# Key and query halves stacked over 128 partitions, and a batch's state in column groups, in an attention and expert kernel

## The chip, the cores and the metric

The kernel runs on 1 core of one Trainium2 chip. The metric is the device time of one execution in microseconds (us). Three executions of the kernel before took 168.05, 169.76 and 167.07 us.

## What is computed

The input x is 8 batches of 256 tokens of 128 values, all float32. Two layers follow each other, each with a residual add:

```
x = x + xattn(layernorm(x), ctx, ctx, igate_w, igate_b, fgate_w, fgate_b, norm_w)
x = x + ffn(layernorm(x), shared_up, shared_down, routed_up, routed_down, router_w)

# xattn, 8 heads of 16:
ig, fg = [q, k, v] @ igate_w.T + igate_b, [q, k, v] @ fgate_w.T + fgate_b
F      = cumsum(log_sigmoid(fg));   log_D = F[s] - F[t] + ig[t]  for t <= s, else -inf
D      = exp(log_D - rowmax(log_D)); C = (q k^T / 4) * D
h      = C @ v / (max(|rowsum(C)|, exp(-rowmax)) + 1e-6)
out    = layernorm over the 16 values of a head, times norm_w

# ffn: 2 shared and 16 routed experts of width 64, the top 4 of a softmax weigh the routed ones
out    = sum over experts of gate * (gelu(x @ up.T) @ down.T)
```

Here k and v are both the context, which is a kernel input.

## The kernel before, in words

One program for all five engines, written by hand: each engine has its own list of instructions in a fixed order, tied together with semaphores. An instruction that waits holds back all that stands behind it in its engine's list.

The work goes by slots, numbered v. Slots 0 to 15 are the attention: a **unit** is four heads of one batch, so a batch has two units and a pair of batches (PAIRS = 4) four. Slots 16 to 51 are 36 chunks of 128 expert rows by 512 tokens, nine for each pair, and three slots close them. Inside slot v an engine works on units v - 1, v and v + 1 at once. In the list of TensorE for slot v stand `exponents(v + 1)` (the exponent of D in `pE`, eight matmuls on fp32r operands, L866 and L870), for even v `make_state(v // 2)` (L899), for odd v the transposes `turn_heads` (L937), in every fourth slot `gates` (L829, L834), then `heads(v - 1)` (L919, L921, L924) and `products(v + 1)` (L889, the product of keys and queries in `pQK`). Then ScalarE takes the exponential (`decay`, L619), GpSimd sets the part above the diagonal to zero (`causal`, L449), and VectorE multiplies by the product (`weigh`, L1211) into C, which `heads` reads.

- `products` multiplies in float32, two heads' rows (32 partitions) at a time. `keys` holds the context twice, once with the odd heads' rows at zero and once with the even heads', loaded by 32 small DMAs. A float32 matmul shows as two records of TensorE, so the eight of a unit are 16.
- The first tile of 128 tokens acts on the second one of a batch through a state, a matrix over 128 context columns and 8 heads x 32 values: `weigh_values` (L1202) scales the values, `make_state` multiplies, `mask_state` (L1218) takes what a head doesn't own to zero, and L921 applies it.
- For each pair, `first_stats`, `first_shift`, `first_rstd` and `first_norm` normalise x, `turn_queries` transposes it into `pS`, `take_queries` scales it into `qT`, `gates` computes both gates from it, `gate_rows` on VectorE runs the scans, `turn_rows` and `read_rows` (L1188) bring the factors to token order.
- GpSimd further copies the values (`values`, L433), finishes the attention of a batch (`finish`, L458 to L468) and computes low halves of weights and of x (L493, L499). VectorE also does `normalizers`, `centre_heads` and `head_variance` (L1230 to L1259).
- The queue of SyncE issues the loads, in the order x, context columns, context rows, keys for pair 0 and 1, then the expert weights, then pairs 2 and 3. GpSimd issues no DMA. In slots 28 to 35 SyncE also spreads gate rows over partitions, from HBM.
- Ahead of the slots stand warm-up matmuls (WARM_UP, WARM_GATES) and the work of unit 0.

## Time and profile before

| | |
|---|---|
| the three executions | 168.05, 169.76, 167.07 us |
| the profiled execution | 166.88 us, of which 165.2 us are its span |
| TensorE / VectorE / ScalarE / GpSimd busy | 146.9 / 112.1 / 108.2 / 103.0 us |
| attention slots, from the first D to the first expert product | about 17 to 98 us of the span |
| expert slots and close | about 98 to 165 us |

The profile is of one execution. PE is TensorE's matmuls, PEld its weight loads, DVE VectorE, ACT ScalarE, POOL GpSimd and SP SyncE; L889 is line 889 of the kernel. Busy time is the union of an engine's instructions, so matmuls that overlap count once, and it counts no DMA issue and no wait. The granted clock of TensorE, 1.00 where it is at its full 2.4 GHz, stands in the rows by stretch below.

### The profile page before, as it was taken

To read this page: it belongs to the slowest core of one execution; us is meant where nothing else is said; L and a number is where in the kernel's file an instruction comes from. 1 tells how busy PE (TensorE), PEld (TensorE's weight loads), DVE (VectorE), ACT (ScalarE), POOL (GpSimd) and SP (SyncE) were. 2 spreads that over 40 slices of the span, in tenths; PEclk is the share of its full clock that TensorE was granted. 3 is DMA by queue.
4 is the path that set the end of the run, shared out by engine and by line. 5 is a ranking of instruction groups with operands and counts; after the bars stand their busy time and mean duration, and the time that the engine had idled before them with its cause. 6 is when DMAs were issued, how large, how long until landed. Compare 5 with 4: busy or idle time off the path is not lost.

```text
span 165.2 us, 3468 instructions
## 1 busy us (share of the span) xinstructions
PE 146.9 (89%) x1145; PEld 106.6 (65%) x1145; DVE 112.1 (68%) x334; ACT 108.2 (65%) x228; POOL 103.0 (62%) x106
## 2 busy tenths in 40 slices
PE   6778789899998899999969969969959999999991
PEld 2244577677767677677747646557847888887830
DVE  2569278988899979797799988632289354553701
ACT  3263828495767778796654587287988887877801
POOL 8706662222560908749999298659756897987910
PEclk9999999999999999999999999999999999999999
DMA  5978990000000000000000000000000993994202
GB/s 152 288 195 274 275 250 12 0 6 0 4 0 0 4 0 0 4 2 0 4 2 4 2 0 0 2 0 0 4 0 20 248 223 92 235 228 119 63 1 64
DMA packets 10864, 11.47 MB, mean 69 GB/s; under 512 B 1200, under 2 KB 7360, under 8 KB 10848
## 3 DMA queue, kind: packets, MB, share of 16 engines
q1 hardware_dynamic: 10608, 10.69, 25.3%
q10 hardware_dynamic: 240, 0.57, 1.2%
q8 instruction: 9, 0.15, 0.4%
q14 instruction: 7, 0.06, 0.1%
HBM read 10.14 MB, written 1.11 MB: 68 GB/s over the span
## 4 chain that ended last, share of the span: by engine, by line
PE 48%; DVE 24%; POOL 8%; issue 7%; ACT 5%; DMA 4%; ACTq 1%; DVEq 0%; POOLq 0%
PE pQK L889 4%; DMA spread<-consts 4%; DVE C L1211 3%; PE pE L1005 3%; PE pE L1006 2%; PE pE L866 2%; PE pE L1007 2%; PE pT L1033 2%; PE pT L1035 2%; PE pT L1034 2%; PE pH L1033 2%; DVE Mrow L1169 2%; DVE vw L1202 2%; PE pH L1035 2%; PE pH L1034 2%
## 5 line engine op out<-in xcount | busy, mean ns | idle before, releaser
L449 POOL TENSOR_SCALAR_AFFINE_SELECT D<-D 128x1024 f32<-128x1024 f32 x16 | 18.1, 1129 | 26.7 <-ACT D L619 26.7
L1211 DVE TENSOR_TENSOR C<-pQK,D 128x1024 f32<-128x1024 f32 x16 | 19.4, 1213 | 6.2 <-POOL D L449 3.8
L706 ACT ACTIVATE sel<-spares 128x512 fp32r<-128x512 f32 x29 | 18.2, 627 | 4.3 <-PE pH L1035 2.4
L619 ACT ACTIVATE D<-pE 128x1024 f32<-128x1024 f32 x16 | 16.3, 1016 | 6.8 <-PE pE L870 6.7
L889 PE MATMUL pQK<-qT,keys 32*128 32x128 f32 x256 | 18.6, 282 | 1.3 <-DVE C L1211 0.7
L1348 DVE TENSOR_TENSOR spares<-pQK,spares 128x512 f32<-128x512 f32 x16 | 10.9, 684 | 12.2 <-ACT spares L696 8.0
L889 PEld LDWEIGHTS pQK<-qT,keys 32*128 32x128 f32 x256 | 15.7, 186 | 4.9 <-issue 4.9
L504 POOL TENSOR_TENSOR Mst<-spares,sel 128x512 fp32r<-128x512 f32 x10 | 13.0, 1305 | 5.7 <-ACT sel L706 5.7
L504 POOL TENSOR_TENSOR Gst<-spares,sel 128x512 fp32r<-128x512 f32 x10 | 12.9, 1294 | 3.1 <-ACT sel L706 2.8
L866 PE MATMUL pE<-sel,Gst 128*128 128x256 f32 x64 | 11.8, 306 | 2.7 <-DVE Gst L1173 2.1
L866 PEld LDWEIGHTS pE<-sel,Gst 128*128 128x128 f32 x64 | 8.6, 188 | 5.2 <-DVE Gst L1173 3.6
L504 POOL TENSOR_TENSOR sel<-spares,sel 128x512 fp32r<-128x512 f32 x9 | 11.6, 1293 | 0.1
L626 ACT ACTIVATE hT<-pH 128x256 f32<-128x256 f32 x16 | 6.1, 378 | 7.7 <-PE pH L924 7.7
L1005 PE MATMUL pE<-x2hi,up_hi 128*128 128x512 f32 x24 | 10.7, 445 | 0.0
L870 PE MATMUL pE<-Mst,sel 128*128 128x256 f32 x64 | 10.3, 282 | 0.0
L650 ACT ACTIVATE x2hat<-x_sb,shift,rstd 128x128 f32<-128x128 f32 x16 | 6.8, 484 | 4.6 <-DVE shift L1279 4.6
L1348 DVE TENSOR_TENSOR spares<-pQK,keys 128x512 f32<-128x512 f32 x8 | 5.5, 690 | 6.0 <-ACT pQK L696 6.0
L1007 PE MATMUL pE<-x2hi,up_lo 128*128 128x512 f32 x24 | 9.5, 394 | 0.0
L1006 PE MATMUL pE<-x2lo,up_hi 128*128 128x512 f32 x24 | 9.5, 394 | 0.0
L870 PEld LDWEIGHTS pE<-Mst,sel 128*128 128x128 f32 x64 | 8.7, 188 | 0.0
L493 POOL TENSOR_TENSOR x2lo<-x2T,x2hi 128x512 fp32r<-128x512 f32 x4 | 5.1, 1276 | 4.8 <-ACT x2hi L662 4.8
L921 PE MATMUL pH<-qdec,state 128*128 128x128 f32 x32 | 7.8, 326 | 0.0
(201 smaller groups left out, 397.3 us busy)
## 6 DMA issues: line engine op xcount, KB each, us to landing
keys<-gate_rows_hbm SPq DMA_DIRECT2D x8, 256.0 KB, 5.5
x_sb<-x SPq DMA_DIRECT2D x4, 256.0 KB, 5.1
ctxT<-ctx_cols SPq DMA_DIRECT2D x4, 256.0 KB, 4.9
ctx_sb<-ctx_rows SPq DMA_DIRECT2D x4, 256.0 KB, 5.3
keys<-ctx_cols SPq DMA_DIRECT2D x32, 32.0 KB, 3.7
D<-gate_rows_hbm SPq DMA_DIRECT2D x4, 256.0 KB, 4.3
C<-gate_rows_hbm SPq DMA_DIRECT2D x4, 256.0 KB, 7.1
out<-spares SPq DMA_DIRECT2D x3, 256.0 KB, 5.8
```

What stands on the lines that cost most here:

```text
L449: nc.gpsimd.affine_select(out=d, in_=d, pattern=[[0, UHEADS * TILES], [1, P]], compare_op=ALU.is_ge, fill=0.0, base=0, channel_multiplier= ...
L504: nc.gpsimd.tensor_tensor(gact_lo[n % 3], gact[n % 4], gact_hi[n % 3].bitcast(F32), ALU.subtract).then_inc(gact_lo_ready, 1)
L619: nc.scalar.activation(D[:, u % 2, :, :, :].rearrange("p h k s -> p (h k s)"), pE[:, :, :, :].rearrange("p h k s -> p (h k s)"), ACT.Exp). ...
L706: nc.scalar.activation(gact_hi[n % 3], gact[n % 4], ACT.Copy).then_inc(gact_hi_ready, 1)
L866: nc.tensor.matmul(pE[:, 2 * half:2 * half + 2, k, :], Gst[:, i % 2, k * P:(k + 1) * P], sel[:, r:r + 2, :], start=(k == 0), stop=False, s ...
L870: last = nc.tensor.matmul(pE[:, j, :, :], sel[:, bb * HEADS + q * UHEADS + j, :], Mst[:, i % 2, :], start=False, stop=True, skip_group_che ...
L889: last = nc.tensor.matmul(pQK[:, 2 * group + e, k, :], keys[rows, e, a + k * P:a + (k + 1) * P], qT[rows, i % 2, t:t + P], start=True, sto ...
L1005: nc.tensor.matmul(up_bank(n), up_hi[:, w], x2hi[:, t], start=True, stop=False)
L1006: nc.tensor.matmul(up_bank(n), up_hi[:, w], x2lo[:, t], start=False, stop=False)
L1007: nc.tensor.matmul(up_bank(n), up_lo[:, w], x2hi[:, t], start=False, stop=True).then_inc(up_in_psum, 1)
L1211: nc.vector.tensor_tensor(C[:, u % 2, :, :, :].rearrange(flat), pQK[:, :, :, :].rearrange(flat), D[:, u % 2, :, :, :].rearrange(flat), ALU ...
L1348: nc.vector.tensor_tensor(gact[n % 4], spread_bank(n), other, ALU.mult).then_inc(gact_ready, 1)
```

## The change

It has four parts.

1. For pairs 1 to 3 the float32 product of keys and queries becomes an fp32r one. ScalarE rounds keys and queries to a high half (`high_keys`, `high_queries`), GpSimd computes the low half (`low_keys`, `low_queries`; the keys of pair 1 have both from GpSimd), SyncE writes each half twice to HBM (`write_keys`, `write_queries`), and GpSimd reads them back as stacks of 16 values x 4 combinations of halves x 2 heads = 128 partitions (`stack_keys`, `stack_queries`). A unit is then four matmuls of 128 partitions by 256 columns. Pair 0 keeps the old product.
2. The state of a batch is computed for four column groups of 32, each with its two heads and 17 columns a head in place of 32, and applied by two matmuls of 32 partitions by 64 columns in place of one of 128 by 128.
3. Norms, transposes and statistics of pairs 1 to 3 stand in earlier slots, `turn_queries(1)` and `gates(1)` stand ahead of the slots, and `decay(0)` ahead of `token_factors(0)`.
4. Storage is shared differently (expert buffers lie in the context's), `gateT` is half as wide, the loads are in another order, and one warm-up matmul is gone.

```diff
+        key_hi, key_lo = x2hi[:, 2 * PTOK:3 * PTOK], x2hi[:, 3 * PTOK:4 * PTOK]
+        query_hi, query_lo = x2lo[:, 2 * PTOK:3 * PTOK], x2lo[:, 3 * PTOK:4 * PTOK]
+        key_stack = sb("key_stack", [P, 2, GROUPS, PTOK], F32R)
+        query_room = sb("query_room", [P, 16 * PTOK], F32R)
+        halves_hbm = nc.dram_tensor("halves_hbm", (2, PAIRS, HEADS * HD, 4, PTOK), F32, kind="Internal").ap()
...
-        state = sb("state", [P, 2, HEADS * VW])
+        vw = sb("vw", [P, 2, HEADS, VN])
+        state = sb("state", [P, 2, 2, VW])
+        own = sb("own", [P, 2, VN])
         D = sb("D", [P, 2, UHEADS, TILES, P])
...
+            return room[:, k * PTOK:(k + 1) * PTOK]
+
+        act = [slot(ctxT, k) for k in range(4)]
+        gact = [slot(ctx_flat, k) for k in range(4)]
+        yT = [slot(vx_flat, k) for k in range(2)]
+        res = [slot(vx_flat, 2 + k) for k in range(2)]
         gact_hi = [selflat[:, k * PTOK:(k + 1) * PTOK] for k in range(3)]
         gact_lo = [selflat[:, 3 * PTOK:4 * PTOK], Gst[:, :, :].rearrange("p i s -> p (i s)"),
...
-        WARM_UP, WARM_GATES, HOLD = 4, 3, 2
+        WARM_UP, WARM_GATES, HOLD = 4, 2, 2
...
-        state_psum = pH[0][:, 2 * P:4 * P]
+        state_psum = pH[0][:, 2 * P:2 * P + 2 * VN]
...
-            def load_keys(i):
...
+            def load_keys():
+
...
+                    sp.dma_start(keys[rows, head % 2, :], ctx_cols[rows, 0:PTOK]).then_inc(keys_loaded, 16)
+
+            def write_queries(i):
+
+                sp.wait_ge(query_hi_ready, i)
+                sp.dma_start(halves_hbm[1, i][:, 0:2, :], twice(query_hi)).then_inc(queries_out[i - 1], 16)
+                sp.wait_ge(query_lo_ready, i)
+                sp.dma_start(halves_hbm[1, i][:, 2:4, :], twice(query_lo)).then_inc(queries_out[i - 1], 16)
+
+            def write_keys(i):
+
+                sp.wait_ge(key_hi_ready, i)
+                sp.dma_start(halves_hbm[0, i][:, 0:3:2, :], twice(key_hi)).then_inc(keys_out[i - 1], 16)
+                sp.wait_ge(key_lo_ready, i)
+                sp.dma_start(halves_hbm[0, i][:, 1:4:2, :], twice(key_lo)).then_inc(keys_out[i - 1], 16)
+
+            def twice(half):
+                return half.bitcast(F32).unsqueeze(1).to_broadcast([P, 2, PTOK])
             load_x(0)
-            load_ctx(0)
+            load_ctx_cols(0)
+            load_ctx_rows(0)
             load_x(1)
-            load_keys(0)
-            load_ctx(1)
-            load_keys(1)
+            load_ctx_cols(1)
+            load_keys()
+            write_keys(1)
+            load_x(2)
+            load_ctx_rows(1)
+            write_queries(1)
+            load_ctx_cols(2)
+            load_x(3)
+            load_ctx_rows(2)
+            load_ctx_cols(3)
             sp.dma_start(up_sb[:, :], up_w).then_inc(weights_loaded, 16)
             sp.dma_start(down_sb[:, :, :], down_w).then_inc(weights_loaded, 16)
+            load_ctx_rows(3)
             for i in range(2, PAIRS):
-                load_x(i)
-                load_ctx(i)
-                load_keys(i)
+                write_keys(i)
+                write_queries(i)
             def store(g, tiles):
                 sp.dma_start(orr[g][:, tiles, :], res[g % 2].rearrange("p (k d) -> p k d", k=PTILES)[:, tiles, :]
...
+                nc.gpsimd.tensor_tensor(query_lo[:, :], qT[:, i % 2, :], query_hi[:, :].bitcast(F32),
+                                        ALU.subtract).then_inc(query_lo_ready, 1)
+
+            def low_keys(i):
+
+                pool.wait_ge(key_hi_ready, i)
+                if i >= 2:
+                    pool.wait_ge(keys_out[i - 2], 32)
+                nc.gpsimd.tensor_tensor(key_lo[:, :], ctxT[:, i * PTOK:(i + 1) * PTOK], key_hi[:, :].bitcast(F32),
+                                        ALU.subtract).then_inc(key_lo_ready, 1)
+
+            def stack_queries(i):
+
+                pool.wait_ge(queries_out[i - 1], 32)
+                pool.wait_ge(stacks_zeroed, 2)
+                if i >= 3:
+                    pool.wait_ge(QK_in_psum, 4 * (i - 1))
+                for a in range(2):
+                    nc.gpsimd.dma_start(query_stack[i % 2][64 * a:64 * a + 64, :, a, :],
+                                        halves_hbm[1, i].rearrange("(g a d) x t -> a (d x) g t", a=2, d=HD)[a]
+                                        ).then_inc(queries_stacked[i - 1], 16)
+
+            def stack_keys(i):
+
+                pool.wait_ge(keys_out[i - 1], 32)
+                if i >= 3:
+                    pool.wait_ge(QK_in_psum, 4 * (i - 1))
+                nc.gpsimd.dma_start(key_stack[:, i % 2, :, :],
+                                    halves_hbm[0, i].rearrange("(g r) x t -> (r x) g t", r=2 * HD)
+                                    ).then_inc(keys_stacked[i - 1], 16)
+
+            def first_key_halves():
+
+                pool.wait_ge(ctxT_loaded[1], 16)
+                nc.gpsimd.tensor_copy(key_hi, ctxT[:, PTOK:2 * PTOK]).then_inc(key_hi_ready, 1)
+                low_keys(1)
+
             def second_pair_norm():
                 pool.wait_ge(ln1_rstd, 2)
                 pool.wait_ge(qT_in_psum, 1)
-                for k in range(PTILES):
+                for k in range(PTILES // 2):
                     last = nc.gpsimd.tensor_scalar(xhat[:, k, :], x_sb[:, PTILES + k, :], mv1[:, 1, k, 0:1],
                                                    rstd1[:, 1, k:k + 1], ALU.subtract, ALU.mult)
-                last.then_inc(xhat_ready, 1)
+                last.then_inc(xhat_half, 1)
             def causal(u):
...
+            first_key_halves()
             second_pair_norm()
+            low_queries(1)
             causal(0)
-            values(1)
+            stack_keys(1)
+            nc.gpsimd.memset(query_stack[0][:, 3:4, :, :].bitcast(F32), 0.0).then_inc(stacks_zeroed, 1)
             for v in range(SLOTS):
                 i, r = divmod(v, 4)
+                if r == 1 and 1 <= i and i + 1 < PAIRS:
+                    stack_queries(i + 1)
                 if v + 1 < UNITS:
                     causal(v + 1)
                 if v == 0:
+                    stack_queries(1)
+                    values(1)
+                if v == 1:
+                    low_keys(2)
+                if v == 2:
+                    stack_keys(2)
+                if v == 5:
+                    low_keys(3)
+                if v == 8:
+                    stack_keys(3)
+                if r == 3 and i + 2 < PAIRS:
+                    low_queries(i + 2)
+                if v == 2:
...
                 if i:
                     act_e.wait_ge(qT_in_psum, i)
...
+                if i == 2:
+                    act_e.wait_ge(QK_in_psum, 4)
                 if i >= 2:
-                    act_e.wait_ge(QK_in_psum, 4 * (i - 1))
                     act_e.wait_ge(rows_read, i - 1)
                 nc.scalar.activation(qT[:, i % 2, :], pS[:, :], ACT.Copy, scale=HD ** -0.5).then_inc(qT_ready, 1)
+
+            def high_queries(i):
+
+                if i >= 2:
+                    act_e.wait_ge(queries_out[i - 2], 32)
+                nc.scalar.activation(query_hi[:, :], pS[:, :], ACT.Copy, scale=HD ** -0.5).then_inc(query_hi_ready, 1)
+
+            def high_keys(i):
+
+                act_e.wait_ge(ctxT_loaded[i], 16)
+                if i >= 2:
+                    act_e.wait_ge(keys_out[i - 2], 32)
+                nc.scalar.activation(key_hi[:, :], ctxT[:, i * PTOK:(i + 1) * PTOK], ACT.Copy).then_inc(key_hi_ready, 1)
             def take_gates(i):
...
+            first_rstd(1)
             take_gates(0)
-            first_rstd(1)
+            first_norm(1)
             high_rows(0)
+            take_queries(1)
+            high_queries(1)
+            decay(0)
             token_factors(0)
-            decay(0)
             query_factors()
-            take_queries(1)
+            first_rstd(2)
             for v in range(SLOTS):
                 i, r = divmod(v, 4)
                 n = v - UNITS
...
-                if r == 1 and i + 1 < PAIRS:
+                if r == 3 and i + 2 < PAIRS:
+                    take_queries(i + 2)
+                    high_queries(i + 2)
+                if r == (1 if i else 0) and i + 1 < PAIRS:
                     take_gates(i + 1)
                 if 1 <= v < UNITS:
                     take_heads(v - 1)
-                if r == 0 and 1 <= i and i + 1 < PAIRS:
-                    take_queries(i + 1)
-                if r == 3 and i + 2 < PAIRS:
-                    first_norm(i + 2)
+                if v == 1:
+                    first_norm(2)
+                    high_keys(2)
+                if v == 4:
+                    first_norm(3)
+                if v == 5:
+                    high_keys(3)
                 if r == 2 and i + 1 < PAIRS:
                     high_rows(i + 1)
...
-                if i == 0:
-                    pe.wait_ge(xhat_half, 1)
-                if i >= 2:
-                    pe.wait_ge(rows_read, i)
+                if i < 2:
+                    pe.wait_ge(xhat_half, i + 1)
+                else:
...
+                    pe.wait_ge(query_hi_ready, i)
+                if i >= 2:
+                    pe.wait_ge(rows_read, i)
...
+                if 1 <= i and i + 1 < PAIRS:
+                    pe.wait_ge(query_hi_ready, i + 1)
...
+                if i == 0:
+                    pe.wait_ge(qT_ready, i + 1)
...
+                    pe.wait_ge(queries_stacked[i - 1], 32)
+                    pe.wait_ge(keys_stacked[i - 1], 16)
+                    for group in range(2):
+                        g = 2 * q + group
+                        for k in range(TILES):
                             t = (bb * TILES + k) * P
-                            last = nc.tensor.matmul(pQK[:, 2 * group + e, k, :], keys[rows, e, a + k * P:a + (k + 1) * P],
-                                                    qT[rows, i % 2, t:t + P], start=True, stop=True,
-                                                    skip_group_check=True)
+                            last = nc.tensor.matmul(pQK[:, 2 * group:2 * group + 2, k, :],
+                                                    key_stack[:, i % 2, g, t:t + P],
+                                                    query_stack[i % 2][:, g, :, t:t + P],
+                                                    start=True, stop=True, skip_group_check=True)
...
-                nc.tensor.matmul(state_psum, ctx_sb[:, 2 * b, :],
-                                 vw[:, b % 2, :, :].rearrange("p h v -> p (h v)"), start=True, stop=True
-                                 ).then_inc(state_in_psum, 1)
+                for g in range(GROUPS):
+                    rows = slice(32 * g, 32 * g + 32)
+                    last = nc.tensor.matmul(state_psum[rows, :], ctx_sb[:, 2 * b, rows],
+                                            vw[:, b % 2, 2 * g:2 * g + 2, :].rearrange("p h v -> p (h v)"),
+                                            start=True, stop=True, skip_group_check=True)
+                last.then_inc(state_in_psum, 1)
...
-                nc.tensor.matmul(bank[:, P:2 * P], state[:, b % 2, q * P:(q + 1) * P], qdec[:, i % 2, bb, :],
-                                 start=True, stop=False, skip_group_check=True)
+                for g in range(2):
+                    rows = slice(32 * (2 * q + g), 32 * (2 * q + g) + 32)
+                    nc.tensor.matmul(bank[64 * g:64 * g + 64, P:2 * P],
+                                     state[rows, b % 2, :, :].rearrange("p a v -> p (a v)"), qdec[rows, i % 2, bb, :],
+                                     start=True, stop=False, skip_group_check=True)
...
+            turn_queries(1)
             exponents(0)
-            turn_queries(1)
+            gates(1)
...
-                if r == 0 and 1 <= i and i + 1 < PAIRS:
-                    turn_queries(i + 1)
...
-                if r == 1 and i + 1 < PAIRS:
+                if r == 1 and 1 <= i and i + 1 < PAIRS:
                     gates(i + 1)
...
+                if r == 2 and i + 2 < PAIRS:
+                    turn_queries(i + 2)
...
-                w = tokq[:, i % 2, 0, bb, :].unsqueeze(2).to_broadcast([P, HEADS, VW])
-                nc.vector.tensor_tensor(vw[:, b % 2, :, :], vx[:, i % 2, bb * TILES, :, :], w, ALU.mult
+                w = tokq[:, i % 2, 0, bb, :].unsqueeze(2).to_broadcast([P, HEADS, VN])
+                nc.vector.tensor_tensor(vw[:, b % 2, :, :], vx[:, i % 2, bb * TILES, :, 0:VN], w, ALU.mult
...
-                nc.vector.tensor_tensor(state[:, b % 2, :], state_psum, const("blockmask"),
-                                        ALU.mult).then_inc(state_ready, 1)
+                nc.vector.tensor_tensor(state[:, b % 2, :, 0:VN], state_psum.rearrange("p (a v) -> p a v", a=2),
+                                        own[:, :, :], ALU.mult).then_inc(state_ready, 1)
...
+            nc.vector.memset(query_stack[0][:, 0:3, :, :].bitcast(F32), 0.0).then_inc(stacks_zeroed, 1)
...
+            first_stats(1)
...
+            first_shift(1)
+            own_of = const("blockmask").rearrange("p (g a v) -> p a v g", g=GROUPS, a=2)[:, :, 0:VN, :]
+            nc.vector.tensor_reduce(own[:, :, :], own_of, AX.X, ALU.add)
             nc.vector.tensor_copy(esel[:, :, :], const("selcol").unsqueeze(2).to_broadcast([P, EXPERTS, HID]))
-            first_stats(1)
             dve.wait_ge(pool_consts, 1)
             gate_rows(0)
+            first_stats(2)
             weigh(0)
...
-                if r == 2 and i + 2 < PAIRS:
-                    first_shift(i + 2)
+                if v == 0:
+                    first_shift(2)
+                if v == 3:
+                    first_shift(3)
...
-                if r == 0 and i + 2 < PAIRS:
-                    first_stats(i + 2)
+                if v == 1:
+                    first_stats(3)
```

## Rows read from the trace of the kernel before

**Rows 1.** Busy time by stretch: length, busy us of each engine (instructions), granted clock, DMA.

```profile
17.00:27.00 10.00, 8.64 (x94) 6.64 (x94) 5.86 (x15) 6.14 (x11) 5.93 (x6) 1.00 0.77 207
27.00:47.00 20.00, 19.26 (x218) 14.68 (x217) 18.01 (x43) 13.50 (x32) 7.02 (x8) 1.00 0.01 2
47.00:66.00 19.00, 17.64 (x207) 13.47 (x206) 17.44 (x44) 13.67 (x33) 9.22 (x12) 1.00 0.00 1
66.00:82.00 16.00, 15.23 (x174) 11.49 (x173) 12.94 (x37) 12.29 (x30) 12.03 (x13) 1.00 0.01 3
82.00:98.00 16.00, 13.31 (x131) 9.31 (x132) 14.84 (x55) 9.16 (x22) 12.25 (x15) 1.00 0.01 2
```

**Rows 2.** Chain of work that ended last, 17 to 66 us: start, us, what.

```profile
21.45 0.83 DVE vw L1202
...
23.49 0.47 PE pE L870 x4
23.96 0.57 PE pS L829 x8
24.53 0.43 PE pS L834 x8
...
37.48 0.70 PE pH L899 x2
...
38.97 0.42 PE pH L921 x2
...
39.74 1.09 PE pQK L889 x16
...
63.51 1.09 PE pQK L889 x16
```

**Rows 3.** The same view, 66 to 98 us.

```profile
75.02 1.30 POOL D L449
...
80.62 1.23 DVE C L1211
...
97.65 0.51 PE pQK L988
```

**Rows 4.** Groups by line: instructions, busy us, mean ns of one, idle before them, what ended it.

```profile
L1211 DVE TENSOR_TENSOR C<-pQK,D 128x1024 f32<-128x1024 f32 x16 | 19.4, 1213 | 6.2 <-POOL D L449 3.8 <-PE pQK L889 1.6 <-issue 0.8
L889 PE MATMUL pQK<-qT,keys 32*128 32x128 f32 x256 | 18.6, 282 | 1.3 <-DVE C L1211 0.7 <-DMA keys<-ctx_cols 0.5
...
L449 POOL TENSOR_SCALAR_AFFINE_SELECT D<-D 128x1024 f32<-128x1024 f32 x16 | 18.1, 1129 | 26.7 <-ACT D L619 26.7
...
L1202 DVE TENSOR_TENSOR vw<-vx,tokq 128x256 f32<-128x256 f32 x8 | 5.1, 642 | 0.1
L493 POOL TENSOR_TENSOR x2lo<-x2T,x2hi 128x512 fp32r<-128x512 f32 x4 | 5.1, 1276 | 4.8 <-ACT x2hi L662 4.8
...
L1218 DVE TENSOR_TENSOR state<-pH,cst 128x256 f32<-128x256 f32 x8 | 3.3, 411 | 0.8 <-PE pH L899 0.8
...
L574 ACT ACTIVATE qT<-pS 128x512 f32<-128x512 f32 x4 | 2.4, 590 | 0.8 <-PE pS L817 0.8
...
L524 POOL MEMSET gateT<- 128x2048 f32 x1 | 1.8, 1807 | 0.0
...
L1289 DVE TENSOR_TENSOR rdif<-pS,rmax 128x64 f32<-128x64 f32 x2 | 0.5, 225 | 0.1
```

**Rows 5.** Timeline, 25 to 45 us: start, us, engine, line, what, idle before it.

```profile
25.09 1.09 POOL L449 TENSOR_SCALAR_AFFINE_SELECT D<-D 128x1024 f32<-128x1024 f32 x1 [1.34 <-ACT D L619]
...
33.65 1.00 ACT L619 ACTIVATE D<-pE 128x1024 f32<-128x1024 f32 x1
...
35.33 0.71 PE L849 MATMUL pS<-erow,spread 40*128 40x128 f32 x4
...
37.00 0.42 DVE L1202 TENSOR_TENSOR vw<-vx,tokq 128x256 f32<-128x256 f32 x1
37.34 1.22 DVE L1211 TENSOR_TENSOR C<-pQK,D 128x1024 f32<-128x1024 f32 x1
...
44.98 0.95 DVE L1202 TENSOR_TENSOR vw<-vx,tokq 128x256 f32<-128x256 f32 x1
```

**Rows 6.** Busy time by stretch as in the first group, two stretches for the DMA alone.

```profile
14.00:18.00 4.00, 2.79 (x15) 1.57 (x13) 2.42 (x6) 2.22 (x5) 3.34 (x4) 1.00 1.00 352
18.00:25.00 7.00, 6.03 (x65) 4.77 (x64) 4.41 (x14) 3.25 (x5) 4.50 (x4) 1.00 0.93 241
```

**Rows 7.** DMA issues: count, KB each, median us from issue to landing.

```profile
keys<-gate_rows_hbm SPq DMA_DIRECT2D x8, 256.0 KB, 5.5
```

**Rows 8.** Timeline of SyncE's queue, 126 to 132 us.

```profile
126.18 5.22 SPq L410 DMA_DIRECT2D keys<-gate_rows_hbm  x8
```

85 lines of the change are left out of this document (51 added, 34 removed).

## The prediction

> **What bounds the kernel now.** I read the busy time by stretch first. Between 27 and 66 us TensorE is busy 36.9 of 39 us and VectorE 35.5; between 66 and 98 us they have 28.5 and 27.8 of 32, with GpSimd at 24.3 [rows 1]. The granted clock is 1.00 throughout, the 2.4 GHz level, so the clock pays for nothing here. Two engines are nearly full, and the DMA is idle from 27 us on. The chain of waits says which of the two sets the pace. From 22 to 66 us it runs mostly through TensorE: the product (L889) stands on it five times between 34 and 66 us, at 34.3, 39.7, 52.8, 58.9 and 63.5, for 1.09 to 1.16 us, the state product (L899) twice at 0.70, its application (L921) five times at 0.42; VectorE's scaling of the values (L1202) is on it as well [rows 2]. From 66 us it runs through VectorE, GpSimd and ScalarE, with TensorE absent until the gates' spread at 97.65 us [rows 3]. The groups by line show that GpSimd is mostly early: it waited 26.7 us for ScalarE's exponential, and VectorE waited for GpSimd's masking only 3.8 us [rows 4]. The expert part isn't touched but for where its buffers lie, and I expect it to shift as a block.
>
> **The change, part by part.** The sum is made against the profiled execution's 166.88 us.
>
> *Products, units 4 to 15.* Sixteen records take 1.09 us on the chain [rows 2]. The new unit is four fp32r matmuls of 128 partitions by 256 columns, which is the shape of L870: four take 0.47 us [rows 2]; I take 0.50. That is 0.59 less a unit, 7.1 us of TensorE's work in twelve units, 2.9 us at the five places on the chain.
>
> *State.* Making it is one float32 matmul of 256 columns, 0.70 us [rows 2]. The new four run in separate column groups over 34 columns; the nearest row is L924, eight records in column groups over 128 columns, 0.35 us [rows 2]. Between 0.1 (34 columns) and 0.35 I take 0.25: 0.45 less a batch, 0.9 us at two places. Applying it is 0.42 us. The two matmuls of 32 partitions cost 0.27 if they run side by side as the old product's pairs do (1.09 us for eight, in pairs), and 0.71 one after the other, as the two of L849 do [rows 5]; I take no change, with -0.15 to +0.29 a unit. The old product put its two row groups in different banks, the new application puts both in one. The Trainium skill, "TensorEngine Tiling (Array Packing)", Gotcha 1: PSUM Pressure, says that row tiles can't access one PSUM bank at the same time; by it the application is at the slow end, which costs 16 x 0.29 = 4.6 us of TensorE's work and some 1.5 us at the five places on the chain. No row of before shows two row groups in one bank.
>
> *VectorE.* Scaling goes from 256 to 136 elements a partition, masking from 256 to 34. At 0.64 and 0.41 us [rows 4] they fall to some 0.34 and 0.2 (L1289, 64 elements, 0.225 [rows 4]): 0.5 us a batch, 4 us in eight batches, 0.6 us of it at three places of the chain.
>
> *What the chain can give back, 27 to 66 us.* TensorE's and VectorE's places sum to 4.4 us there. VectorE bounds it: it has 3.5 us of idle time [rows 1] and loses 2 us of work in these four batches, 5.5 us at most. I take -4.0 (0 to -5.5). From 66 to 98 us it has 4.2 us of idle time and loses 1.5. TensorE isn't on the chain there, but at 15.2 of 16 us until 82 it is one reason for the gaps. I take a little under half, -2.6 (0 to -5.7).
>
> *Start.* `gates(1)`, 0.57 + 0.43 us on the chain at 24 us [rows 2], moves to where TensorE waited; VectorE has the statistics of pair 2 behind it before `weigh(1)`, and L1202 loses some 0.4 of 0.83 us. Added ahead of `causal(2)`, which began at 25.09 [rows 5], are one subtraction of 1.28 us (as L493 [rows 4]), a key copy and subtraction, and the issue of three DMAs from GpSimd. No row shows such an issue. The nearest are SyncE's, eight in 5.22 us [rows 8]; I take 0.65, with up to 1.3 (a pass of GpSimd over as many elements). What this start wins is worth something only if the next item lets it through.
>
> *The DMA wait in slot 2.* This is the change's main new wait. `stack_keys(2)` stands on GpSimd behind `causal(3)` and waits until both halves of pair 2's keys are in HBM; behind it stand the memset of `gateT` (now 0.9 us, half of 1.81 [rows 4]) and `causal(4)`, which VectorE's `weigh(4)`, then `heads(4)` and `products(5)` need. SyncE's queue ahead of that write holds, from about 17 us, pair 1's queries (two halves of 128 x 2 x 512 floats, 1.05 MB), seven loads (2.49 MB with the expert weights) and the keys themselves (1.05 MB); GpSimd's stacks of pair 1 take 2.1 MB of the same engines. 6.7 MB at 352 GB/s (14 to 18 us, where the weights' long rows moved [rows 6]) is 19 us, so 36.0; at 241 GB/s (18 to 25 us [rows 6]) it is 27.8 us, so 44.8. With 0.65 + 0.9 + 1.09 us behind, `weigh(4)` starts at 38.6 or at 47.4, against 37.34 before [rows 5]. The rows of the halves are 2 KB long, nearer to the weights than to x with its 512-byte rows, so I take 352: +1.3 us at this point, start included (-1.5 to +10).
>
> *Later waits.* `turn_rows` now waits for `high_queries`: the exponential ends at 34.65 [rows 5], two copies of 0.59 (as L574 [rows 4]) end at 35.8, and L849 began at 35.33 [rows 5]. That is 0.5 us twice, of which VectorE, busy until then, hides some: +0.8 (0 to +1). On ScalarE `take_heads` stands behind the same copies; `turn_heads` needs it a slot later. The stacks of queries 2 and 3 are issued two slots, some 9 us, after the rounding; a subtraction (1.28) and a landing of 5.5 us [rows 7] fit in, barely: 0 (to +2). VectorE's scaling took 0.42 us with GpSimd idle and 0.95 us beside its pass [rows 5]; four more passes of 1.28 us inside the slots give +0.5 (0 to +1.5).
>
> Sum: 1.3 - 4.0 - 2.6 + 0.8 + 0.5 = -4.0, so 162.9 us for the profiled execution. The median of the executions stands 0.7% above it, 168.05: 164.0 us, 2.4% faster.
>
> **Rivals.**
> 1. *VectorE takes over at once.* TensorE's relief ends in waits for VectorE, whose list is full between 27 and 66 us. Only its own removed work and a little idle time come back, -2 and -1, and the waits take +2 in all: 167 us. For it speaks 35.5 of 39 us; against it that TensorE holds the chain there.
> 2. *The DMA queue stops GpSimd in slot 2*, slower. At 241 GB/s the same sum gives +10 at `weigh(4)`; with -5.3 for the rest it is 172.8 us with the same 0.7%. It decides when the 6.7 MB take more than some 23 us, under 290 GB/s. For it: the expert part and the loads of x never held 290 for long. Against it: 352 over 4 us with long rows.
> 3. *Everything is given back.* The DMA is in time, VectorE has no gap in either stretch, the start gives 1 us: -1 - 5.5 - 5.7 + 1.3 is -11; with a fifth of the gaps left, -9: 159 us.
> 4. *GpSimd's DMA issues are held by VectorE.* The contention in the two rows of L1202 would then also hold each of the nine issues for up to one VectorE instruction, 1.21 us [rows 4]. Eight of them stand ahead of a masking inside the slots; at half an instruction each, 4.8 us, with a third of it hidden, it is +3 on 164.0, 167 us. The Trainium skill, "SBUF — State Buffer", SBUF: two separate sides, states that a DMA issued from GpSimd can't write its descriptors while VectorE holds the port that the two share. That rule has the two L1202 rows on its side.
>
> That the product doesn't get faster at all would need fp32r at float32's pace; L866 and L870 run this shape already, so I leave it no chance of its own.
>
> **Numbers.** Forecast 0.38, rival 1 0.22, rival 2 0.20, rival 3 0.15, rival 4 0.05. The forecast's own range is 161 to 166.5 us, with the bounds of the start and of the application step in it. From 158.5 (about rival 3) to 171.5 (most of rival 2 below its centre) leaves out 0.2. About 2%, 3.4 us, is what a measurement of this kernel can tell from no change. Faster by more: two thirds of the forecast, rival 3 and little of rival 1, 0.44. Within: a third of the forecast, rivals 1 and 4, and a mild form of rival 2, 0.34. Slower: rival 2 mostly, 0.22.
>
> **What would show it.** Four matmuls of the new product at about 0.5 us, VectorE's scaling near 0.34 and masking near 0.2 us. The application of the state at 0.42 us or at 0.7. GpSimd's masking of unit 4 starting near 37.5 us with a DMA wait ahead of it; at 33.5 without one the wait was free, at 45 it is rival 2. DMA above 290 GB/s from 17 to 36 us. VectorE at over 95% from 38 to 66 us. Expert part of unchanged length. It is wrong if GpSimd's queue waits for DMA again in slots 5 and 9, or if the start, not the slots, makes the difference.

## The result

The changed kernel takes 180.13 us (median of four executions, 178.71 to 182.71) where the kernel before takes 168.81 beside it: 1.068 times as long, 95% interval 1.052 to 1.084. The forecast was 164.0 us and the range ended at 171.5. Medians below are over all executions; ratios with their intervals leave out those over 1.5% above the kernel's fastest, so the two can differ, and a dash stands where one execution was left.

The profiled execution took 182.71 us, with a span of 180.6, 15.4 more than before; it is the slowest of the four, so some 4 of the 15.4 us are its own. First the busy time by stretch, in the columns of [rows 1], changed kernel:

```profile
9.00:17.00 8.00, 5.97 (x38) 3.19 (x37) 7.19 (x19) 4.57 (x11) 5.12 (x4) 0.73 0.56 176
17.00:27.00 10.00, 8.91 (x75) 6.85 (x74) 6.48 (x18) 6.28 (x13) 6.95 (x8) 0.84 0.68 192
27.00:47.00 20.00, 17.85 (x140) 13.53 (x139) 10.35 (x30) 9.78 (x21) 3.92 (x4) 0.59 1.18 282
47.00:66.00 19.00, 14.84 (x169) 10.12 (x168) 15.08 (x29) 11.34 (x26) 13.37 (x14) 0.92 0.81 197
66.00:82.00 16.00, 14.49 (x138) 10.59 (x136) 11.98 (x31) 9.66 (x21) 12.29 (x15) 0.68 0.75 184
82.00:98.00 16.00, 13.04 (x141) 9.99 (x138) 13.44 (x37) 11.61 (x30) 11.20 (x12) 1.00 0.12 16
```

Two things were not there before. Between 27 and 47 us VectorE works 10.4 us where it worked 18.0 [rows 1], GpSimd 3.9 of 20, and the DMA is full. And the granted clock is 0.59 and 0.68 in stretches where it was 1.00. TensorE is busy for 17.85 us there with 140 instructions, before for 19.26 with 218; part of the smaller count is that a stacked product is four records and not sixteen.

GpSimd's timeline from 31 us (start, us, line, what, idle time before it and its end) shows the first:

```profile
31.86 1.28 POOL L497 TENSOR_TENSOR x2hi<-ctxT,x2hi 128x512 fp32r<-128x512 f32 x1 [2.16 <-ACT x2hi L697]
34.43 1.38 POOL L539 TENSOR_SCALAR_AFFINE_SELECT D<-D 128x1024 f32<-128x1024 f32 x1 [1.28 <-ACT D L742]
47.44 0.80 POOL L516 DMA_DIRECT2D key_stack<-halves_hbm  x1 [11.64 <-DMA halves_hbm<-x2hi]
48.23 0.97 POOL L633 MEMSET gateT<- 128x1024 f32 x1
49.14 1.11 POOL L539 TENSOR_SCALAR_AFFINE_SELECT D<-D 128x1024 f32<-128x1024 f32 x1
```

The chain of waits goes through the same transfer:

```profile
31.86 1.29 POOL x2hi L497
...
33.17 13.99 DMA halves_hbm<-x2hi
```

The low half of pair 2's keys is ready at 33.1 us, its write lands at 47.2. GpSimd stands in `stack_keys(2)` for 11.6 us with the masking of unit 4 behind it, and VectorE's `weigh(4)` starts at 50.34 us, against 37.34 [rows 5].

For the rest I use milestones: the starts of `weigh(u)` (L1211 of before, L1365 now) on VectorE's timeline.

| us | weigh(1) | (1) to (4) | (4) to (15) | (15) to the experts | experts, first to last |
|---|---|---|---|---|---|
| before | 24.59 | 12.75 | 51.97 | 8.95 | 58.21 |
| changed | 26.05 | 24.29 | 53.62 | 9.69 | 58.31 |

The differences are 1.5, 11.5, 1.65, 0.7 and 0.1 us, 15.4 in all. The 11.5 are two things: 8.4 us lie between weigh(3) and weigh(4), at the wait, and 3.1 us ahead of weigh(3), where the clock was 0.50 from 27 us on. As notable is the third column: eleven units in which 6.6 us were to be won lost 1.65.

### The profile page after: what moved, and what is told of

Read it like the earlier page. It is cut to its first block, busy times and chain, and to the rows that moved or that the text cites. A ratio compares the mean times of both kernels' runs of the same rounds, so it can differ in the third digit from the quotient of the medians.

```text
span 180.6 us, 3366 instructions
## 1 busy us (share of the span) xinstructions
PE 154.1 (85%) x1079; PEld 110.1 (61%) x1079; DVE 117.3 (65%) x337; ACT 111.6 (62%) x235; POOL 118.6 (66%) x122
## 4 chain that ended last, share of the span: by engine, by line
PE 45%; POOL 13%; ACT 11%; DMA 10%; DVE 9%; issue 6%; SPq 3%; DVEq 0%; ACTq 0%; POOLq 0%
DMA halves_hbm<-x2hi 8%; PE pE L1158 3%; DMA x2hat<-ctx_cols 3%; POOL D L539 3%; DVE C L1365 3%; PE pE L1160 2%; PE pE L1159 2%; SPq L401 2%; PE pE L1221 2%; PE pT L1186 2%; PE pT L1188 2%; PE pT L1187 2%; PE pH L1186 2%; PE pQK L1035 2%; PE pH L1187 2%
## 5 line engine op out<-in xcount | busy, mean ns | idle before, releaser
L1365 DVE TENSOR_TENSOR C<-pQK,D 128x1024 f32<-128x1024 f32 x16 | 19.5, 1216 | 9.3 <-POOL D L539 6.6
L829 ACT ACTIVATE sel<-ctx_sb 128x512 fp32r<-128x512 f32 x29 | 18.2, 627 | 4.3 <-PE pH L1188 2.3
L1502 DVE TENSOR_TENSOR ctx_sb<-pQK,ctxT 128x512 f32<-128x512 f32 x16 | 10.9, 683 | 12.1 <-PE pQK L1141 6.1
L594 POOL TENSOR_TENSOR Mst<-ctx_sb,sel 128x512 fp32r<-128x512 f32 x10 | 13.0, 1302 | 5.7 <-ACT sel L829 5.7
L1035 PE MATMUL pQK<-query_room,key_stack 128*128 128x256 f32 x48 | 10.3, 344 | 5.6 <-DVE C L1365 3.4
L594 POOL TENSOR_TENSOR Gst<-ctx_sb,sel 128x512 fp32r<-128x512 f32 x10 | 12.9, 1294 | 3.1 <-ACT sel L829 2.8
L1035 PEld LDWEIGHTS pQK<-query_room,key_stack 128*128 128x128 f32 x48 | 7.6, 221 | 8.9 <-DVE C L1365 5.7
L594 POOL TENSOR_TENSOR sel<-ctx_sb,sel 128x512 fp32r<-128x512 f32 x9 | 11.7, 1296 | 0.2
L1007 PEld LDWEIGHTS pE<-Mst,sel 128*128 128x128 f32 x64 | 11.3, 242 | 0.2 <-DVE Mst L1331 0.2
L516 POOL DMA_DIRECT2D key_stack<-halves_hbm x3 | 2.6, 877 | 11.6 <-DMA halves_hbm<-x2hi 11.6
L1502 DVE TENSOR_TENSOR ctx_sb<-pQK,key_stack 128x512 f32<-128x512 f32 x8 | 5.5, 690 | 6.0 <-ACT pQK L819 6.0
L1025 PE MATMUL pQK<-qT,x2hat 32*128 32x128 f32 x64 | 7.2, 390 | 2.2 <-DMA x2hat<-ctx_cols 1.9
## 6 DMA issues: line engine op xcount, KB each, us to landing
ctx_sb<-ctx_rows SPq DMA_DIRECT2D x4, 256.0 KB, 10.6
```

What stands on the lines that cost most here:

```text
L594: nc.gpsimd.tensor_tensor(gact_lo[n % 3], gact[n % 4], gact_hi[n % 3].bitcast(F32), ALU.subtract).then_inc(gact_lo_ready, 1)
L829: nc.scalar.activation(gact_hi[n % 3], gact[n % 4], ACT.Copy).then_inc(gact_hi_ready, 1)
L1007: last = nc.tensor.matmul(pE[:, j, :, :], sel[:, bb * HEADS + q * UHEADS + j, :], Mst[:, i % 2, :], start=False, stop=True, skip_group_che ...
L1035: last = nc.tensor.matmul(pQK[:, 2 * group:2 * group + 2, k, :], key_stack[:, i % 2, g, t:t + P], query_stack[i % 2][:, g, :, t:t + P], st ...
L1365: nc.vector.tensor_tensor(C[:, u % 2, :, :, :].rearrange(flat), pQK[:, :, :, :].rearrange(flat), D[:, u % 2, :, :, :].rearrange(flat), ALU ...
L1502: nc.vector.tensor_tensor(gact[n % 4], spread_bank(n), other, ALU.mult).then_inc(gact_ready, 1)
```

## The experiments

Eighteen kernels were run. "Clock" is the mean granted clock of the profiled execution, "w" are milestones as above, read from the profiled execution. The kernel before took 166.9 to 167.4 us (medians) beside the eighteen.

| run | median us | ratio, 95% | clock | w1 | w3 to w4 | w6 to w7 | w4 to w15 |
|---|---|---|---|---|---|---|---|
| before | | | 1.00 | 24.59 | 4.62 | 5.62 | 51.97 |
| changed | 180.13 | 1.052 to 1.084 | 0.884 | 26.05 | 13.03 | 6.82 | 53.62 |
| e1 | 170.02 | - | 0.948 | 23.93 | 6.11 | 5.45 | 53.73 |
| e2 | 181.32 | - | 0.922 | 24.15 | 12.25 | 7.52 | 56.82 |
| e3 | 183.20 | 1.082 to 1.099 | 0.896 | 24.17 | 6.19 | 7.49 | 53.43 |
| e4 | 172.49 | 1.008 to 1.019 | 0.949 | 23.55 | 5.56 | 7.49 | 53.78 |
| e5 | 169.41 | 1.006 to 1.023 | 0.997 | 23.96 | 5.28 | 5.49 | 52.84 |
| e6 | 167.78 | 1.000 to 1.007 | 0.989 | 23.50 | 5.57 | 7.48 | 51.05 |
| e7 | 179.77 | 1.068 to 1.082 | 0.957 | 23.88 | 14.65 | 7.15 | 52.49 |
| e8 | 179.20 | - | 0.913 | 23.58 | 10.71 | 6.68 | 53.08 |
| e9 | 170.20 | 1.011 to 1.025 | 0.959 | 23.98 | 5.64 | 7.49 | 51.98 |
| e10 | 172.35 | 1.027 to 1.037 | 0.970 | 25.11 | 5.57 | 10.56 | 54.50 |
| e11 | 169.74 | 1.011 to 1.025 | 0.990 | 24.35 | 5.18 | 6.07 | 55.73 |
| e12 | 171.39 | 1.019 to 1.036 | 0.938 | 23.99 | 6.07 | 7.58 | 53.55 |
| e13 | 170.12 | 0.992 to 1.010 | 0.969 | 24.20 | 5.57 | 5.92 | 49.74 |
| e14 | 185.97 | 1.102 to 1.118 | 0.888 | 25.78 | 6.07 | 5.80 | 66.26 |
| e15 | 183.35 | 1.084 to 1.101 | 0.931 | 22.37 | 6.07 | 6.10 | 67.00 |
| e16 | 167.72 | 0.995 to 1.009 | 0.988 | 24.94 | 4.63 | 5.62 | 51.97 |
| e17 | 167.14 | 0.992 to 1.001 | 0.929 | 25.22 | 6.87 | 5.91 | 49.61 |
| e18 | 170.96 | 1.010 to 1.032 | 0.967 | 23.92 | 6.08 | 5.80 | 51.56 |

The theory at the outset: the transfers' bytes hold GpSimd in slot 2, and a falling clock takes back what the smaller products give. Rivals: the wait is a matter of order; the bytes are harmless and the new arithmetic or the new lists lose the time.

### The wait in slot 2

**e2_keys2_late**, the stack of pair 2's keys issued in slot 5:

```diff
                 if v == 2:
-                    stack_keys(2)
                 if v == 5:
+                    stack_keys(2)
```

> The changed kernel with the stacking of pair 2's keys moved on GpSimd from slot 2 to slot 5, behind the masking of unit 6, so that slots 2 to 4 don't wait for the write of the keys. Theory A (that wait in GpSimd's queue, 11.6 us, is the loss): the wait for keys is gone, weigh(4) starts at 38 to 41 us instead of 50.3, the time falls by 8 to 11 us, to 169 to 172. Rival (the wait only moves: the DMA engines are full until 47 us, so that the next instruction that needs them, the stacking of pair 1's queries at the product of unit 4 or pair 2's in slot 5, waits instead): the time falls by less than 4 us, to 176 or more, with a new DMA wait of 5 us or more on GpSimd or TensorE.

GpSimd's wait was gone and little or nothing was gained: three of four executions took 181.2 to 181.6 us, one 176.5. TensorE now waited 6.8 us ahead of the product of unit 4, until 42.06 us. The profile names no releaser for it, but of pair 1's query stacks, issued at 23.4 us, one took 17.9 us to land, the time at which TensorE went on. Waits of this run, 27 to 50 us (total, times, longest):

```profile
PEld pQK L1034 <- issue: 7.4, 2, 7.0
```

**e3_keys2_first**, the writes of pair 2's key halves ahead of x of pair 3 and the weights in SyncE's queue:

```diff
+            load_ctx_rows(2)
+            write_keys(2)
             load_x(3)
```

> The changed kernel with SyncE's list changed alone: the two writes of pair 2's keys stand ahead of x and context columns of pair 3 and of the expert weights, 1.7 MB less ahead of them. GpSimd's list is that of the changed kernel, the stacking of pair 2's keys in slot 2 included. If the landing of the write is set by the bytes ahead of it at some 280 GB/s, it lands 6 us earlier: the wait of 11.6 us in slot 2 falls to 5 to 7, and the time falls by 4 to 6 us. If it is set by something else (GpSimd's own reads of 2.1 MB that share the engines, or the software queue), the wait stays above 9 us and the time falls by less than 3 us.

This run says little. SyncE's own wait for the halves held back the load of x of pair 3, whose statistics stand early in VectorE's list, and made that the late thing:

```profile
DVE st L1295 <- DMA x_sb<-x: 15.3, 1, 15.3
...
POOL key_stack L518 <- DMA halves_hbm<-x2hi: 4.9, 1, 4.9
```

GpSimd's wait fell from 11.6 to 4.9 us, as expected with 1.7 MB less ahead, but the run mainly shows that a write moved ahead in a queue that waits for its source blocks every load behind it.

**e8_weights_late**, the two loads of expert weights (15.7 and 17.7 us to land) issued behind pair 2's key halves:

```diff
-            sp.dma_start(up_sb[:, :], up_w).then_inc(weights_loaded, 16)
-            sp.dma_start(down_sb[:, :, :], down_w).then_inc(weights_loaded, 16)
...
                 write_keys(i)
+                if i == 2:
+                    sp.dma_start(up_sb[:, :], up_w).then_inc(weights_loaded, 16)
+                    sp.dma_start(down_sb[:, :, :], down_w).then_inc(weights_loaded, 16)
```

> The changed kernel with the loads of the experts' weights (up_sb and down_sb, 15.7 and 17.7 us from issue to landing) issued behind the first key halves of pair 2 instead of ahead of them. Theory (the halves wait in the queues behind what was issued before them, so the 14 us of their writing is mostly other loads' bytes): GpSimd's wait of 11.6 us in slot 2 shrinks by 4 to 8 us and weigh(4), at 50.3, comes at 43 to 47; time 173 to 177. Rival (the halves' own writing, two copies of 4 planes in 1 KB and 2 KB rows, is what takes the 14 us): the wait stays at 10 us or more, time 179 to 181.

weigh(4) came at 43.66 us, in the theory's interval, but GpSimd still waited 9.9 us for the key halves, 1.7 less than in the changed kernel and not the 4 to 8 less that were expected. From (1) to (4) it took 20.1 us in place of 24.3. The median hardly moved (179.20); in the profiled execution the experts began 13.7 us after weigh(15), with the clock at 0.51 from 98 to 110 us. One of its four executions took 176.1 us. The fairer neighbour is e7 below, which has the weights ahead and, like e8, full clock up to 34 us: there GpSimd waited 13.8 us and weigh(4) came at 48.38. Against it e8's wait is 3.9 us shorter, and 1.2 MB at the 282 GB/s of 27 to 47 us are 4.2 us. Fewer bytes ahead shorten the wait at about the rate of the queues, but 1.2 MB are not enough.

**e12_stack_from_pair2** took out 4.2 MB and two of GpSimd's subtractions: pair 1 has the old product. The load of up_sb (0.6 MB) moved to the end of SyncE's loads, where it waits for pair 1's last product.

```diff
-            write_keys(1)
-            write_queries(1)
+            for head in range(HEADS):
+                sp.dma_start(keys1[rows, head % 2, :], ctx_cols[rows, PTOK:2 * PTOK]).then_inc(keys1_loaded, 16)
...
-                if i == 0:
+                if i <= 1:
```

> The changed kernel with pair 1 on the old product (its keys by eight small loads), so that only pairs 2 and 3 are stacked: 4.2 MB of transfers and two of GpSimd's subtractions are gone from the start, and up_sb is loaded after slot 8. Theory (what is late in slot 2 is the sum of bytes ahead of pair 2's key halves, 8.1 MB between 14 and 47 us): with 4 MB less they land by 33 us, GpSimd's wait falls from 11.6 us to under 2, weigh(4) comes at 38 to 40, time 168 to 172 with some loss left to the clock. Rival (the waiting is a matter of order in the queues or of what GpSimd reads, and comes back in slots 5 and 8): GpSimd or TensorE waits 4 us or more for a landing of pair 2 or 3, time 175 or more.

171.39 us, 8.7 less than the changed kernel by the medians and 6.8 by the ratios (1.028 and 1.068), and weigh(4) at 38.80. GpSimd's timeline:

```profile
33.51 1.02 POOL L522 DMA_DIRECT2D key_stack<-halves_hbm  x1 [1.94 <-DMA halves_hbm<-x2hi]
34.53 0.97 POOL L636 MEMSET gateT<- 128x1024 f32 x1
35.44 1.11 POOL L545 TENSOR_SCALAR_AFFINE_SELECT D<-D 128x1024 f32<-128x1024 f32 x1
```

The wait is 1.9 us where it was 11.6, so the bytes ahead of pair 2's halves are the cause of that wait. Stacking pair 1, its bytes and its passes together, is the greater part of the loss: 6.8 of 11.4 us by the ratios. Up to 47 us a write of key halves lands in 3.1 us here (median of three), in the changed kernel in 8.5 (of four).

**e10_trip_unwaited** kept all transfers and let nobody wait for a stack.

```diff
-                pool.wait_ge(keys_out[i - 1], 32)
...
-                                    halves_hbm[0, i].rearrange("(g r) x t -> (r x) g t", r=2 * HD)
+                                    any_rows.rearrange("(g r) x t -> (r x) g t", r=2 * HD)
```

> As e6_no_trip_warm (repeats in units 2 to 15, products on zeros, 167.8 us), but with all transfers of the changed kernel: SyncE writes the halves twice, GpSimd issues the nine stack transfers at their places, reading other rows of the same shape from HBM, and neither GpSimd nor TensorE waits for a half to land. It leaves out the data dependence alone. Theory (the waits for landings are the cost, 10 us at weigh(4) and more later): 168 to 171 us. Rival (the transfers' bytes delay the loads of x and context that the early slots need, or the issues on GpSimd cost a microsecond each on the chain): 174 us or more.

172.35 us, between two neighbours with the same repeated matmuls: e6 at 167.78, which has no transfers, and e7 at 179.77, which has the transfers and the waits. So GpSimd's and TensorE's waiting for the landings costs 7.4 us (7.1 by the ratios), and the transfers without it 4.6. Neither bound was met quite: weigh(4) is at 39.89, so the early slots are fine, and w6 to w7 is 10.6 us. Waits from 46 to 58 us:

```profile
POOL x2hi L497 <- ACT x2hi L697: 5.5, 1, 5.5
...
DVE Gst L1333 <- ACT Gst L721: 3.7, 1, 3.7
ACT x2hi L697 <- DMA halves_hbm<-x2hi: 3.7, 1, 3.7
```

One buffer holds the key halves. ScalarE may round pair 3's keys only after pair 2's have been written out, and the exponential and the gate rows queue behind it: a third wait on the same transfers.

### What the new arithmetic gives, and what takes it

**e1_state_only**: the kernel before with part 2 of the change alone.

```diff
-                nc.tensor.matmul(state_psum, ctx_sb[:, 2 * b, :],
...
+                for g in range(GROUPS):
+                    rows = slice(32 * g, 32 * g + 32)
+                    last = nc.tensor.matmul(state_psum[rows, :], ctx_sb[:, 2 * b, rows],
```

> The kernel before with the state part of the change alone: 17 columns a head, made in four column groups, applied by two matmuls of 32 partitions. Nothing else moves. Theory A (the loss of the whole change is the round trip of the halves through HBM, the state part is a gain): the state product falls from 0.70 to 0.3 us, its application stays at 0.42, VectorE loses 4 us of work, and the time falls by 1 to 3 us, to about 166. Theory B (two row groups in one bank make the application slow, and it shares in the loss): the application takes 0.7 us, 16 x 0.3 = 4.8 us more work for TensorE, and the time rises by 1 to 3 us. Theory C (the loss is TensorE's clock, which falls as soon as TensorE has less work): the granted clock drops below 1.00 here too, with the time at or above that of before.

**e4_no_trip**: the changed kernel, products from zeroed stacks.

```diff
-                sp.dma_start(halves_hbm[0, i][:, 0:3:2, :], twice(key_hi)).then_inc(keys_out[i - 1], 16)
...
-                                                    key_stack[:, i % 2, g, t:t + P],
+                                                    query_stack[1][:, g, 0, t:t + P],
```

> The changed kernel without the round trip: the halves are rounded and subtracted as before, but not written to HBM and not read back, and the products of pairs 1 to 3 multiply stacks that hold zeros (so their values are not the reference's). All else stands: it is the price of the transfers and their waits, and the ceiling of what better placement could give. Theory A (the transfers are the whole loss): 158 to 164 us, under the kernel before, since the products take 0.5 us in place of 1.1. Theory C (with less work TensorE's clock falls): the granted clock falls below 1.00 in the attention slots even without any wait on DMA, the products take 0.9 us again, and the time is 166 or more.

e4 came out slower than before by 0.8 to 1.9%. Of e1's executions three took 170.0 to 171.5 us at mean clocks of 0.939 to 0.948, and one 166.0 at 0.990, 1.1 us below before's 167.09: no verdict can rest on one execution, but it points to a small gain that the clock takes back. Busy time by stretch of e4:

```profile
63.00:66.00 3.00, 2.67 (x39) 1.72 (x37) 2.96 (x5) 2.98 (x8) 2.84 (x5) 1.00 0.00 0
66.00:69.00 3.00, 0.98 (x6) 0.75 (x7) 2.90 (x5) 1.85 (x6) 2.34 (x2) 1.00 0.00 0
69.00:72.00 3.00, 3.00 (x27) 1.95 (x25) 2.86 (x10) 2.44 (x7) 0.21 (x1) 0.60 0.01 3
72.00:75.00 3.00, 3.00 (x19) 2.17 (x18) 1.27 (x3) 2.06 (x5) 3.00 (x3) 0.50 0.04 8
```

TensorE works 1 us of three, and the clock granted next is 0.50, the 1.2 GHz level, for some 14 us. In the changed kernel it falls to the same level near 13 us, behind TensorE's wait of 1.9 us for the keys; at 26 us, for 13 us, where TensorE had been busy for 0.41 us of one microsecond and for 0.94 of the one ahead of it; and at 43 us, after TensorE had stood through most of 41 to 43. The gap alone doesn't decide it: in e3, the same program up to there, TensorE waited 1.95 us for the keys and the clock stayed at 1.00 to 17 us. Up to 68 us e4 had full clock and no transfers at all, and even there weigh(4) to weigh(11) took 31.98 us against 33.50: 1.5 us won, where the sum had 4.0 up to 66 us. e1, which has only the new state, took 31.73 us for the same stretch, so the stacked products show no gain of their own there.

**e5_state_warm, e6_no_trip_warm, e7_after_warm, e11_before_warm**: e1, e4, the changed kernel and the kernel before, each with four full-array matmuls a unit more.

```diff
-                for k in range(TILES):
+                for n in range((2 if 2 <= u else 1) * TILES):
+                    k = n % TILES
```

> The kernel before with the 17-column state, and with the first four matmuls of each unit's exponents (L889 of before, 128x128 weights, 256 columns) issued twice for units 2 to 15. The repeats start the same sums afresh, so nothing computed changes; TensorE gets 56 more full-array matmuls at about 0.29 us of record, some 1.1 us a unit of its own queue, most of it in time in which it waits anyway. Theory (the 17-column state by itself is a small gain; what cost e1_state_only its time is that TensorE's granted clock fell to 0.50 in places once the 512-column product was gone): with the repeats the clock stays at 1.00 or near it, and the time comes to 164 to 168 us. Rival (the clock fall is a symptom that costs nothing, or the smaller state matmuls are themselves slower): the clock recovers but the time stays at 170, or the clock falls as before.

> As e4_no_trip (no round trip of the halves through HBM, the stacks hold zeros, so the cost of all transfers and waits of the stacking is left out), with the first four matmuls of each unit's exponents issued twice for units 2 to 15. Theory (the halved TensorE work takes the clock down and the slower clock returns the gain): clock near 1.00 through slots 4 to 15, time 165 to 169 against 172.5 of e4_no_trip. Rival (VectorE and ScalarE set the pace whatever the clock): 171 to 173 at the restored clock. If the repeats themselves were on the path at full price, 56 of them at 0.14 us would add 8 us: 180.

> The changed kernel with the same repeated matmuls in units 2 to 15, nothing else altered. Theory: the clock's part of the loss, put at some 4 us from the spread of the changed kernel's own runs (182.71 us at a mean clock of 0.884, 178.71 at 0.968), comes back: 175 to 178 us; the 11.6 us wait of GpSimd for the key halves in slot 2 stays, since TensorE does nothing for it. Rival (the clock falls because TensorE stands still during that wait, so no repeated matmul can hold it): clock still at 0.50 in the slots behind the wait, time 179 to 182.

> The kernel before with the repeats in units 2 to 15 and nothing else: the price of the repeats where the clock is at 1.00 anyway. Between 37 and 66 us they stand on the chain at 0.46 us a unit and at some six places; theory: +1 to +3 us, 168.5 to 170.5, which then has to be taken off what e5 and e6 show. Rival (TensorE waits enough to hide them): within 0.5 us of before.

The repeats raised the mean clock in three of them (0.948 to 0.997, 0.949 to 0.989, 0.884 to 0.957 in the profiled executions). They cost 2.8 us where the clock had been full (e11), so e5 and e6 are read against e11. The state alone: 169.41 against 169.74, nothing that can be told. State and stacked products without transfers: 167.78 against 169.74, some 2 us, or 2.4 by the ratios (1.004 and 1.018); against e5 the products have 1.6 us of it. e7 is no faster than the changed kernel (ratios 1.075 and 1.068, the intervals overlap), a miss for its theory of 175 to 178; the rival's time came out, though not its clock of 0.50 behind the wait (0.70 from 34 to 47 us, 0.88 to 57). With the transfers in place, the clock is not the main loss.

**e9_no_trip_warm10**, e4 with repeats from unit 10 only:

> As e4_no_trip (the halves are computed but not moved; the stacks hold zeros), with the exponents' first four matmuls issued twice only for units 10 to 15, where the chain does not run through TensorE and where e4's clock fell. e6 had the repeats in every unit and they stood on the chain between 37 and 67 us, at 0.46 us each. Theory (the stacked product and the small state are worth a little once neither transfers nor clock take it back): as e4 up to weigh(11), near 70 us, then at full clock to the first operation of the experts at about 96.5 to 98: time 164.5 to 166.5, 0.5 to 2% faster than before. Rival (VectorE, ScalarE and GpSimd hold the pace from unit 10 on and TensorE gave nothing before): 167 to 168, as e6.

170.20 us, a miss for both sides. The clock fell in other places (0.79 from 9 to 17 us, 0.87 from 34 to 47, 0.84 from 66 to 74). It led to the next cause, though: w6 to w7 is 7.5 us in e4, e6 and e9 alike and 5.6 before. GpSimd in e9:

```profile
44.49 1.09 POOL L519 TENSOR_SCALAR_AFFINE_SELECT D<-D 128x1024 f32<-128x1024 f32 x1 [2.90 <-ACT D L722]
47.26 1.61 POOL L489 TENSOR_TENSOR x2hi<-ctxT,x2hi 128x512 fp32r<-128x512 f32 x1 [1.68 <-ACT x2hi L677]
48.84 1.00 POOL L528 TENSOR_TENSOR y<-hc,hrstd 128x256 f32<-128x256 f32 x1
49.92 0.79 POOL L533 TENSOR_TENSOR y<-y,cst 128x256 f32<-128x256 f32 x1
50.79 0.80 POOL L538 TENSOR_TENSOR x_sb<-y,x_sb 128x256 f32<-128x256 f32 x1
51.54 0.81 POOL L477 COPY vx<-ctx_sb 128x512 f32<-128x512 f32 x1
52.30 1.09 POOL L519 TENSOR_SCALAR_AFFINE_SELECT D<-D 128x1024 f32<-128x1024 f32 x1
```

The second row is `low_keys(3)`. It waits 1.7 us for ScalarE's rounding and then takes 1.6; the finishing of a batch and the values stand behind it, and only then comes the masking that weigh(7) needs.

**e13_no_low_halves**, e9 without GpSimd's subtractions:

```diff
                 if v == 5:
-                    low_keys(3)
```

> As e9_no_trip_warm10 (170.2 us), and GpSimd's subtractions for the low halves are gone too (and its copy of pair 1's key half); ScalarE's roundings stay. It leaves out the low halves and all transfers. Theory (the one in slot 5 stands ahead of GpSimd's finishing of a batch and of its next masking, and makes weigh(7) 1.9 us late in every kernel with the new lists: 7.5 us after weigh(6) against 5.6 before): the distance from weigh(6) to weigh(7) falls to 5.5 to 6 us, the distance from weigh(11) to weigh(15) shrinks too, time 165.5 to 167.5. Rival (the lateness is ScalarE's roundings or the new place of the norms): distance still above 7 us, time 169 to 170.5.

w6 to w7 5.92 us, w4 to w15 49.74 against 51.98 in e9 and 51.97 before. The same stretch of GpSimd:

```profile
45.70 0.79 POOL L526 TENSOR_TENSOR y<-hc,hrstd 128x256 f32<-128x256 f32 x1
46.57 0.74 POOL L531 TENSOR_TENSOR y<-y,cst 128x256 f32<-128x256 f32 x1
47.38 0.73 POOL L536 TENSOR_TENSOR x_sb<-y,x_sb 128x256 f32<-128x256 f32 x1
48.06 1.01 POOL L475 COPY vx<-ctx_sb 128x512 f32<-128x512 f32 x1
49.02 1.09 POOL L517 TENSOR_SCALAR_AFFINE_SELECT D<-D 128x1024 f32<-128x1024 f32 x1
```

The masking begins at 49.0, not 52.3. So GpSimd's pass costs 1.6 us at this place, most of the 2.2 us between the two runs over these eleven units; another 0.75 lie behind weigh(11), where e9's clock was the lower one (0.95 against 1.00 from 74 to 82 us). It is about as much as the arithmetic gives. The total did not follow (ratio 1.001): the clock of the profiled execution was 0.81 and 0.84 between 9 and 27 us, and weigh(4) came 15.6 us after weigh(1).

**e17_no_halves**, e13 without ScalarE's roundings either:

```diff
-                nc.scalar.activation(query_hi[:, :], pS[:, :], ACT.Copy, scale=HD ** -0.5).then_inc(query_hi_ready, 1)
...
-                    pe.wait_ge(query_hi_ready, i + 1)
+                    pe.wait_ge(qT_ready, i + 2)
```

> As e13_no_low_halves, and ScalarE's roundings of keys and queries are gone as well, with turn_rows waiting for the plain copy of the queries instead of the rounded one. It leaves out both halves and all transfers: what is left of the change is the arithmetic of TensorE and VectorE and the order of the lists. Theory (in slots 3 and 7 TensorE waited 1.27 us for the second copy of pS, ahead of turn_rows, in e13: weigh(4) 5.57 us after weigh(3) against 4.62 before): the distance falls to 4.8 to 5.1 us, and the time is 163.5 to 166.5 us. Rival (the norms' and roots' new places on ScalarE ahead of its exponential hold the slot, whatever the roundings): distance 5.3 us or more, time 166.5 to 168.5.

It was to explain w3 to w4, 5.57 us in e4, e6 and e13 and 4.62 before. In e13 TensorE had stood there for the second copy of the queries:

```profile
35.95 0.74 PE L1005 MATMUL pQK<-query_room 128*128 128x256 f32 x4
37.96 0.68 PE L956 MATMUL pS<-erow,spread 40*128 40x128 f32 x4 [1.27 <-ACT x2lo L660]
```

By the numbers the rival's side came out, 6.87 us and 167.14; but the clock of the profiled execution was 0.50 from 27 to 34 us, so the distance doesn't settle it. The time is not told apart from before, ratio 0.992 to 1.001. This is a kernel without transfers, without halves, with the new arithmetic and the new order of the lists; that order (part 3) was in no run by itself. Its ten executions are worth more for the clock: 165.42 us at a mean of 0.990, 165.34 and 165.76 at 0.979, 166.01 at 0.978, 167.42 at 0.969, 169.54 at 0.949, 171.23 at 0.929. The four above 0.97 lie under the fastest of the thirteen executions of before beside them (166.69): at that clock this kernel is 0.9 to 1.6 us under before's median. The program is the same, and a hundredth of mean clock goes with about 1 us.

**e16_before_gates2**, the kernel before with one warm-up matmul fewer:

```diff
-        WARM_UP, WARM_GATES, HOLD = 4, 3, 2
+        WARM_UP, WARM_GATES, HOLD = 4, 2, 2
```

> The kernel before with two warm-up matmuls behind products(0) in place of three (WARM_GATES, part 4 of the change) and nothing else. The kernels with the new lists had a granted clock of 0.73 to 0.83 between 9 and 17 us in most executions, those built on the kernel before 1.00. Theory (the fall there is from TensorE's wait of 1.9 us for the keys, not from the missing warm-up): clock 1.00 there, time within 0.5 us of before. Rival (the third warm-up held it): clock at 0.8 or below between 9 and 17 us, time up to 2 us longer.

Two of four executions kept a mean clock of 1.00 and took 166.97 us; two had 0.988 and 0.976 and took 168.5. In the profiled one of these the clock is 1.00 from 9 to 17 us and falls behind it:

```profile
17.00:27.00 10.00, 8.60 (x70) 6.51 (x70) 5.54 (x15) 4.64 (x8) 5.67 (x6) 0.83 0.84 199
```

The theory holds for the place it named; by the median the missing matmul is worth no more than 0.7 us (up to 0.5 was expected). Whether it makes the falls likelier is not shown: two of the seven executions of before beside it took 168.4 and 168.8 us as well.

### Is there a version that wins

**e14_stack2_later** and **e15_stack2_later_warm**: e12 with GpSimd's work for pair 3 in later slots, without and with repeats from unit 10.

```diff
-                if v == 5:
+                if v == 6:
                     low_keys(3)
-                if v == 8:
+                if v == 10:
                     stack_keys(3)
+                    stack_queries(3)
```

> As e12_stack_from_pair2 (171.4 us) with GpSimd's work for pair 3 in other slots: the low keys of pair 3 from slot 5 to slot 6, its low queries from 7 to 8, and the issues of its stacks from 8 and 9 to 10. Nothing left out. Theory as for e13: weigh(7) comes 5.6 to 6.5 us after weigh(6) where e12 had 7.6, and the time falls by 1.5 to 2.5 us, to 169 to 170. Rival (the passes cost the same wherever they stand, since VectorE's passes are slower beside them): 171 to 172.

> As e14 with the exponents' first four matmuls twice in units 10 to 15, where the granted clock of e12 was 0.71 to 0.89 between 66 and 82 us. Theory (clock and GpSimd's order are what is left of the loss once pair 1 is not stacked): 166 to 169 us, the mean granted clock above 0.97. Rival (the repeats stand on the chain as they did in the kernel before, +2.8 us for fourteen units): 0 to 1 us slower than e14.

w6 to w7 fell to 5.8 and 6.1 us with the computation whole, so the order of GpSimd's list is shown as the cause there. But I had put the issues too late, and the loads of up_sb behind them. e14, 60 to 95 us:

```profile
PE pQK L1042 <- DMA query_room<-halves_hbm: 6.6, 1, 6.6
ACT up_hi L807 <- DMA up_sb<-up_w: 5.3, 1, 5.3
```

**e18_stack2_low6_warm** kept e12's issues and moved only `low_keys(3)` to slot 6.

> As e12_stack_from_pair2 (171.4 us), with the low keys of pair 3 in slot 6 in place of slot 5, and the exponents' first four matmuls twice in units 10 to 15; the stacks are issued where e12 has them. Nothing left out. It is the version that the runs point to. Theory: weigh(7) 5.6 to 6.5 us after weigh(6), the landings of pair 3 as in e12, clock above 0.96 from 66 us on, time 168 to 170: between e12 and the kernel before. Rival (a landing of pair 3 comes too late once its halves are made a slot later, as in e14 where TensorE waited 6.6 us): weigh(12) late by 3 us or more, time above 173.

170.96 us, slower than before by 1 to 3%, and by its median 0.4 us under e12. weigh(4) to weigh(15) is 51.56 us, 0.4 better than before; the start is where it stays behind (clock 0.79 and 0.84 from 9 to 27 us, 16.2 us from weigh(1) to weigh(4)). No version of the change beat the kernel before.

## Why the prediction was wrong, step by step

**The DMA wait in slot 2** (+1.3 taken, +10 the upper end). The mechanism, its place and who stands behind it were right; what failed is the rate. I took 352 GB/s because the halves' rows are 2 KB long. The changed kernel moved, in two stretches:

```profile
17.00:33.00 16.00, 14.91 (x120) 11.30 (x118) 9.86 (x29) 9.74 (x20) 9.35 (x10) 0.71 0.91 225
33.00:47.00 14.00, 11.85 (x95) 9.08 (x94) 6.97 (x19) 6.32 (x14) 1.52 (x2) 0.62 1.13 284
```

That is 7.6 MB at 253 GB/s, against 6.7 MB at 352. The row of 241 GB/s [rows 6] was the nearer one, as it had many transfers of different shapes in flight, like the new stretch; 352 came from four microseconds in which the weights' long rows were most of what moved. With 241 the same sum gave 47.4 us for weigh(4); it was 50.3, and 48.4 in e7, whose clock was full up to 34 us. The rest is 0.9 MB and a dearer issue. The slot's wait was also counted once: e2 and e10 show two more behind it, TensorE's, by its time for pair 1's queries (7 us), and ScalarE's for the buffer (3.7 us).

**Rival 2** is what happened. Its condition (under 290 GB/s) was met at 282 from 27 to 47 us; its 172.8 us was still too small, since it gave the rest -5.3 where the rest was +1.65 behind weigh(4) and some 2 around the slots.

**Products.** From first start to last end four matmuls take 0.74 us at full clock, and on the chain of e12 0.67 where 0.50 was predicted. But the exponents behind them take 0.47 there where they took 0.66 in the kernel before, so a unit saves 0.61 us, 0.59 predicted; where `turn_rows` stands behind the product it saves 0.42. At half clock the four take 1.2 us, no faster than the old product at full clock. **State.** Making it takes 0.27 us (0.25 predicted). Applying it, in the kernel before and in the changed one:

```profile
38.90 0.49 PE L921 MATMUL pH<-qdec,state 128*128 128x128 f32 x2
...
54.88 0.43 PE L1073 MATMUL pH<-qdec,state 32*64 32x128 f32 x4
```

Two tiles of 32 rows write to one bank in 0.43 us, less than the 0.49 of the one matmul of 128 rows (0.36 against 0.42 on the chain), where 0.71 would have been two in sequence. The sum had taken no change here. By the rule of the Trainium skill, "TensorEngine Tiling (Array Packing)", Gotcha 1: PSUM Pressure, it would have been the slow end; no run here shows that cost. TensorE's own prices hold, at full clock.

**VectorE.** Masking is 0.18 us (0.2 predicted). Scaling by itself is 0.28 us, better than 0.34, but the groups by line have:

```profile
L1356 DVE TENSOR_TENSOR vw<-vx,tokq 128x136 f32<-128x136 f32 x8 | 5.4, 669 | 0.1
```

Half the elements, and 669 ns where it had 642 [rows 4]. Four of the eight took 0.28 to 0.30 us; the ones at 24.22 and 55.95 us, beside GpSimd's masking, took 1.32 and 1.71. In sum VectorE's scaling takes 5.4 us where it took 5.1, so 2.4 of the 4 us of relief did not come.

**What the chain can give back** (-6.6 us to 98 us) is the second failed step. Without transfers, with the clock nearly full and GpSimd's passes out, weigh(4) to weigh(15) won 2.2 us (e13). I had added up the places at which TensorE stood on the chain. That another wait was close behind at each of them (for VectorE's Gst, for ScalarE's copies, for GpSimd's masking) is argued from the timelines, and no run separates these.

**Later waits** (+0.8 and +0.5). The wait of `turn_rows` exists, 1.27 us in e13 and 1.40 at 67.8 us in the changed kernel, and w3 to w4 is 0.95 longer; that it is its cause stays argued, as e17 had the wrong clock there. GpSimd's passes were put at +0.5 for VectorE's slowing; the place of one ahead of the masking cost 1.6 to 1.8 us at weigh(7) (e9 and e13, e12 and e18). The prediction's own sign of being wrong showed as well: in slot 5, ahead of the stacks of pair 2's queries, GpSimd waited 2.6 us for DMA in the changed kernel and 1.9 in e12. In slots 8 and 9 it did not.

**Start** (a gain, at least). weigh(1) came 1.5 us later in the changed kernel, but that is its clock and not the transfers: e2 is the same program up to there with the clock at 1.00 from 9 to 17 us in place of 0.73, and has it at 24.15, 0.4 us earlier than before. The four warm-up matmuls behind the keys took 3.78 us in the changed kernel and 1.98 in e2. e4, without transfers, has it 1 us earlier.

**The clock.** "So the clock pays for nothing here" was read off the kernel before and carried over to one that asks less of TensorE. It is the term the sum didn't have. Up to weigh(3) e2 shows its size, as the lists are the same: 33.53 us at full clock, 37.31 in the changed kernel, 3.8 us. How much of that is left at the end is not settled, since an earlier GpSimd waits longer for the same transfer (13.8 us in e7). The four executions run from 182.71 us at 0.884 to 178.71 at 0.968, 4 us for 0.084, and e7's repeats, with a price of up to 2.8 us of their own, made no difference.

**Rival 4.** GpSimd's issue took 0.80 us at 47.44, when VectorE was idle, and 1.02 at 33.51 in e12, beside `weigh(3)`: at most 0.2 us of holding, so the rule of the Trainium skill, "SBUF — State Buffer", SBUF: two separate sides, decided nothing here. The issue itself, 0.8 to 1.0, was dearer than the 0.65 taken.

## What to carry to other kernels

A round trip through memory that is to run "ahead" is priced by all the bytes in the queues before it, at the rate of the busiest mixed stretch seen, and followed to every buffer that it frees. Work taken from an engine that is on the chain in short pieces is worth only the distance to the next engine's wait; ask which of GpSimd's and ScalarE's new passes stand ahead of a handoff. And a kernel may lose its granted clock when it is made leaner, as e1 and e4 did in most executions: price the plan at both levels.

## What was not expected of the hardware

After stretches in which TensorE hardly worked, the full load that followed was granted 0.50 for some 5 us in the changed kernel and up to 14 in e4, and after a milder one for 13 us. But in e2 and e3 gaps of 1.7 and 1.95 us passed without a fall where one of 1.9 was followed by one in the changed kernel, with the same program up to there. DMA busy shares of 1.13 to 1.18 went with only 282 to 284 GB/s. VectorE's pass over 136 elements took 0.28 us with GpSimd idle, 1.32 and 1.71 beside its masking, and 0.29 twice beside another pass of GpSimd.
